# Fetching twenty gather tiles of layer two inside layer one, copying X1T in halves, and spreading the early loads of layer two

### What does this kernel compute?

```python
h = relu(layernorm(x))                                   # layer one
x = x + ((1 + eps) * h + segment_sum(h[src], dst)) @ W + b
h = relu(layernorm(x))                                   # layer two
msg = relu(concat([h[dst], h[src], edge_attr, u[0]]) @ W1.T + b1)
x = x + relu(concat([h, segment_sum(msg, dst), u[0]]) @ W2.T + b2)
```

### What does the change do?

1. The YS ring has 13 slots in place of 8. In layer one, in every second turn from t = 9 on, POOL issues one fetch of a `dst` tile after its XG fetches: 20 fetches, the whole of windows 0 to 4. At the end of layer one it still issues 32, now windows 5 to 12, and in layer two window t + 13 after turn t.
2. The copy from PSUM to X1T is done in two halves of 512 columns; the first starts when the left half of `z` is made, and TensorE turns the left four chunks back when the left half is copied.
3. The loads for the first windows of layer two (`load_window` 0 to 2, `load_h1` 0 to 2, `load_x1t` 0 and 1) are issued between i = 24 and i = 40 of layer one and no longer around its end.

```diff
+DST_FROM, LOAD_FROM = 9, 24
-            Y_SLOTS, E_SLOTS, D_SLOTS = 3, 3, 8
+            Y_SLOTS, E_SLOTS, D_SLOTS = 3, 3, 13
             def fast_sync(sp):
...
-                    if i == NB - 3:
-                        load_window(0)
-                        load_window(1)
-                    if NB - 2 <= i < NB:
-                        load_h1(i - NB + 2)
-                    if i == NB:
-                        load_x1t(0)
-                        load_window(2)
-                load_h1(2)
-                load_x1t(1)
+                    u, what = divmod(i - LOAD_FROM, 6)
+                    if 0 <= u < 3 and what == 0:
+                        load_window(u)
+                    if 0 <= u < 3 and what == 2:
+                        load_h1(u)
+                    if 0 <= u < 2 and what == 4:
+                        load_x1t(u)
             def fast_pool(pool):
+                def fetch_dst(t, c):
+                    nc.gpsimd.indirect_dma_start(
+                        out=YS[:, t % D_SLOTS, c, :], out_offset=None, in_=h1_dram[0:min(t + 2, NB) * SUPER, :],
+                        in_offset=bass.IndirectOffsetOnAxis(ap=PW[:, t, c, 1:2], axis=0))\
+                        .then_inc(ys_in[t % D_SLOTS], 16)
...
                 for t in range(NB):
...
+                    k = (t - DST_FROM) // 2
+                    if (t - DST_FROM) % 2 == 0 and 0 <= k < 4 * (D_SLOTS - 8):
+                        for s in range(S_SLOTS):
+                            pool.wait_ge(h1_stored[s], 16 * len(range(s, k // 4 + 2, S_SLOTS)))
+                        fetch_dst(k // 4, k % 4)
...
-                for t in range(D_SLOTS):
-                    fetch_dst(t)
+                for t in range(D_SLOTS - 8, D_SLOTS):
+                    for c in range(4):
+                        fetch_dst(t, c)
...
             def fast_scalar(act):
...
-                        act.wait_ge(z_made, i + 1)
                         if i >= S_SLOTS:
                             act.wait_ge(x1t_stored[i % S_SLOTS], 16 * (i // S_SLOTS))
-                        nc.scalar.activation(X1T[:, i % S_SLOTS, :], ps[1][:, :], ACT.Identity,
-                                             bias=K[:, C_B0:C_B0 + 1]).then_inc(x1t_ready, 1)
+                        for half in range(2):
+                            act.wait_ge(z_made if half else z_left, i + 1)
+                            at = slice(half * HALF, (half + 1) * HALF)
+                            nc.scalar.activation(X1T[:, i % S_SLOTS, at], ps[1][:, at], ACT.Identity,
+                                                 bias=K[:, C_B0:C_B0 + 1]).then_inc(x1t_ready, 1)
             def fast_tensor(pe):
...
-                        pe.wait_ge(x1t_ready, t + 1)
                         if t >= 2:
                             pe.wait_ge(h1_ready, t - 1)
                         for j in range(CHUNKS):
+                            if j % 4 == 0:
+                                pe.wait_ge(x1t_ready, 2 * t + 1 + j // 4)
...
-                            last = nc.tensor.matmul(ps[1][:, at], w0s[:, :], RT[:, at], start=False, stop=True,
-                                                    skip_group_check=True)
-                        last.then_inc(z_made, 1)
+                            nc.tensor.matmul(ps[1][:, at], w0s[:, :], RT[:, at], start=False, stop=True,
+                                             skip_group_check=True).then_inc(z_made if half else z_left, 1)
```

More of the change, by code:

```diff
@@ L322, in gnn_kernel @@
             rt_right = sem("rt_right")
+            z_left = sem("z_left")
             z_made = sem("z_made")
@@ L404, in fast_sync @@
                     if 0 <= t < NB:
-                        sp.wait_ge(x1t_ready, t + 1)
+                        sp.wait_ge(x1t_ready, 2 * t + 2)
                         sp.dma_start(x1t_dram[:, columns(t)], X1T[:, t % S_SLOTS, :]).then_inc(x1t_stored[t % S_SLOTS], 16)
@@ L440, in fast_pool, with fetch_src @@
             def fast_pool(pool):
+                def fetch_dst(t, c):
[3 more added lines that the diff above has]
+                        .then_inc(ys_in[t % D_SLOTS], 16)
+                def fetch_src(t):
+                    for c in range(TILES):
+                        nc.gpsimd.indirect_dma_start(
+                            out=YG[:, t % E_SLOTS, c, :], out_offset=None, in_=h1_dram,
+                            in_offset=bass.IndirectOffsetOnAxis(ap=PW[:, t, c, 0:1], axis=0))\
+                            .then_inc(yg_in[t % E_SLOTS], 16)
                 for t in range(NB):
@@ L480, in fast_pool @@
                         pool.wait_ge(sel_made, t + 1)
-                        fetch_dst(t + D_SLOTS)
+                        for c in range(4):
+                            fetch_dst(t + D_SLOTS, c)
             def fast_vector(dve):
@@ L714, in fast_tensor @@
                             at = slice(half * HALF, (half + 1) * HALF)
-                            last = nc.tensor.matmul(ps[1][:, at], w0s[:, :], RT[:, at], start=False, stop=True,
-                                                    skip_group_check=True)
-                        last.then_inc(z_made, 1)
+                            nc.tensor.matmul(ps[1][:, at], w0s[:, :], RT[:, at], start=False, stop=True,
+                                             skip_group_check=True).then_inc(z_made if half else z_left, 1)
                 pe.wait_ge(rt_left, NB)
                 pe.wait_ge(rt_right, NB)
-                pe.wait_ge(x1t_ready, NB)
+                pe.wait_ge(x1t_ready, 2 * NB)
                 pe.wait_ge(h1_ready, NB)
```

### Where does the old version spend its time?

One profiled execution on the slowest core, in us unless ns is written; L12 is line 12 of the kernel. 1 busy time (PEld: TensorE's weight loads), 2 busy tenths in 40 slices (PEclk: granted clock), 3 DMA queues, 4 the chain that ended last, 5 costly groups with the idle time before them and its releaser, 6 DMA issues.

```text
span 1021.2 us, 16823 instructions
## 1 busy us (share of the span) xinstructions
PE 932.3 (91%) x4861; PEld 651.6 (64%) x4861; DVE 550.4 (54%) x1653; ACT 635.7 (62%) x1377; POOL 699.7 (69%) x743
## 2 busy tenths in 40 slices
PE   0599999999999999839999999999999999999997
PEld 0366666666666666527676766766667666667674
DVE  3799999999999999512222322232223222223221
ACT  0499999999999999824444544444444444444443
POOL 2777666666666667757777777777777777777710
PEclk9999999999999999959999999999999999999999
DMA  3568888888888887955777777777777777777762
GB/s 113 135 196 246 244 250 245 232 240 241 242 248 234 243 237 243 266 167 146 217 231 247 213 219 249 219 218 229 235 214 209 208 220 227 225 220 208 212 199 104
DMA packets 259740, 221.80 MB, mean 217 GB/s; under 512 B 66220, under 2 KB 229488, under 8 KB 259648
## 3 DMA queue, kind: packets, MB, share of 16 engines
q1 hardware_dynamic: 236464, 175.10, 58.4%
q0 software_dynamic: 22144, 45.40, 15.2%
q10 hardware_dynamic: 1040, 0.22, 0.1%
HBM read 143.56 MB, written 77.07 MB: 216 GB/s over the span
## 4 chain that ended last, share of the span: by engine, by line
PE 40%; POOL 34%; issue 11%; ACT 6%; DMA 4%; DVE 1%; POOLq 0%; ACTq 0%
POOL YG L463 20%; POOL YS L455 13%; PE ps L702 11%; PE ps L715 9%; ACT X1T L644 5%; PE pw L694 5%; PE ps L710 4%; DMA YG<-h_scratch,pair_windows 3%; PE pw L778 2%; PE ps L706 2%; PE ps L756 2%; PE ps L751 1%; POOL XG L446 1%; PE pw L794 1%; ACT H L619 1%
## 5 line engine op out<-in xcount | busy, mean ns | idle before, releaser
L446 POOL DMA_INDIRECT XG<-in_x_dram,pair_windows x245 | 244.2, 997 | 126.3 <-issue 73.5
L463 POOL DMA_INDIRECT YG<-h_scratch,pair_windows x245 | 247.9, 1012 | 80.4 <-issue 71.6
L455 POOL DMA_INDIRECT YS<-h_scratch,pair_windows x196 | 190.6, 973 | 59.6 <-issue 59.6
L588 DVE TENSOR_TENSOR XR<-ZR,XR 128x1024 f32<-128x1024 f32 x49 | 60.0, 1225 | 284.5 <-DMA XR<-x1t_scratch 257.7
L607 ACT ACTIVATE H<-XD,NMR,RX 128x128 f32<-128x128 f32 x392 | 164.3, 522 | 3.1 <-DVE NMR L514 3.1
L654 ACT ACTIVATE ZR<-ps,c_cols 128x1024 f32<-128x1024 f32 x49 | 54.6, 1114 | 166.5 <-PE ps L761 166.5
L619 ACT ACTIVATE H<-pw,NMR,RX 128x128 f32<-128x128 f32 x392 | 142.0, 474 | 1.1 <-DVE NMR L514 1.1
L702 PE MATMUL ps<-OH,HE 128*128 128x368 f32 (+1 forms) x392 | 124.7, 461 | 0.0
L756 PE MATMUL ps<-OH,M 128*128 128x368 f32 (+1 forms) x392 | 124.0, 459 | 0.0
L756 PEld LDWEIGHTS ps<-OH,M 128*128 128x128 f32 x392 | 74.5, 190 | 55.9 <-issue 23.4
L715 PE MATMUL ps<-RT,w0s 128*128 128x512 f32 x196 | 97.4, 618 | 2.6 <-ACT RT L629 0.9
(11 more groups left out here) (94 smaller groups left out, 1568.2 us busy)
## 6 DMA issues: line engine op xcount, KB each, us to landing
XD<-in_x_dram SPq DMA_DIRECT2D x49, 512.0 KB, 4.3
x1t_scratch<-X1T SPq DMA_DIRECT2D x49, 512.0 KB
h_scratch<-H SPq DMA_DIRECT2D x49, 512.0 KB
YD<-h_scratch SPq DMA_DIRECT2D x49, 512.0 KB, 6.1
XR<-x1t_scratch SPq DMA_DIRECT2D x49, 512.0 KB
out_dram<-XR SPq DMA_DIRECT2D x49, 512.0 KB, 7.2
EA<-in_eaT_dram SPq DMA_DIRECT2D x98, 160.0 KB
XG<-in_x_dram,pair_windows POOLq DMA_INDIRECT x245
```

The source lines that it names most:

```text
L446: nc.gpsimd.indirect_dma_start(out=XG[:, t % G_SLOTS, c, :], out_offset=None, in_=x, in_offset=bass.IndirectOffsetOnAxis(ap=PW[:, t, c, 0: ...
L455: nc.gpsimd.indirect_dma_start(out=YS[:, t % D_SLOTS, c, :], out_offset=None, in_=h1_dram[0:min(t + 2, NB) * SUPER, :], in_offset=bass.Ind ...
L463: nc.gpsimd.indirect_dma_start(out=YG[:, t % E_SLOTS, c, :], out_offset=None, in_=h1_dram, in_offset=bass.IndirectOffsetOnAxis(ap=PW[:, t, ...
```

### How long did it take before?

| | before |
|---|---|
| median of 3 runs (lowest to highest) | 1025.91 us (1024.25 to 1028.63) |
| the profiled execution's own time | 1023.2 us |
| its span | 1021.2 us |
| mean granted TensorE clock over the span | 0.987 |
| busy share of the span: PE, DVE, ACT, POOL | 91%, 54%, 62%, 69% |
| last H1 store of layer one ends, first source fetch | 442.72 us, 442.98 us |
| turn of layer one (L715 on the chain at 395.03, next at 403.01) | 7.98 us |
| fetch of YG (L463), of YS (L455), mean of one | 1012 ns, 973 ns |

### What was expected?

It took layer one as a PE-ACT loop with DVE nearly full, and layer two as limited by POOL during nine-tile turns. 2.5 + 1 + 3 = 6.5 us off 1025.9 gave 1019.5 us, 8 in 10 between 1012.5 and 1025.

### Faster or slower?

The edit saved 1.0% of the run time.

| | before | after |
|---|---|---|
| median (lowest to highest) | 1026.46 us (1024.25 to 1028.63, 4 runs) | 1016.02 us (1013.81 to 1018.38, 4 runs) |
| ratio after / before | | 0.9899, 95% interval 0.9864 to 0.9934 |
| profiled execution, own time / span | 1023.2 / 1021.2 us | 1018.38 / 1016.6 us |
| last `z` of layer one starts | 426.93 us | 425.57 us |
| first source fetch of layer two | 442.98 us | 438.27 us |

The kernel is 10.4 us faster, 1.0%. The profiled execution of after is the slowest of its four, and that of before (1023.2 us) is faster than all four timed ones, so the two spans lie only 4.6 us apart. In this pair layer two, from its first source fetch to the end of the span, takes 578.2 and 578.3 us, and the whole difference lies ahead of it.

The account below looks back on a forecast made before the run.

Parts of the forecast that it names:

- the halves: Layer one: X1T copied in two parts fills ACT's idle time, PE stops waiting; 0.05 us for each of 49 turns, 2.5 us.
- shorter last store: Seam between layers: loads that ran beside the last H1 store (6.20 us) have moved ahead; 1 us won.
- the fetches: Layer two: 20 dst fetches moved ahead end POOL's nine-tile turns after turn 35, not 40; 5 x 0.60 = 3.0 us.
- the cap that the prediction put on the halves: Layer one: little can be won, as DVE is busy 98.13 of 100 us, 7.83 us of a 7.98 us turn.
- The rival: Layer one: added fetches slow DVE or delay XG, 0.5 us in 20 turns, X1T split wins nothing; 1032 us; slower: 0.08.

### Why the prediction had the direction and the range right, and where its sum was off

The prediction said 6.5 us faster in three terms: 2.5 us from the halves in layer one, 1 us from a shorter last store, 3 us from the fetches. Measured were 10.4 us (1026.46 to 1016.02 us, ratio 0.9899, interval 0.9864 to 0.9934). **The main cause is the copy to X1T in two halves: with it alone the kernel took 1018.54 against 1024.32 us, ratio 0.993 (0.9905 to 0.9954), which is 7.2 us by the ratio over all runs and 5.8 us between the medians.** Added to the fetches the halves took the ratio from 0.9977 to 0.988, and added to the loads from 0.9987 to 0.9921. The range held although its largest gain was put at about a third of its size: the range was 12.5 us wide, and that width is no merit of the sum.

**The halves: mechanism right, size wrong by nearly three times.** Before, a turn of layer one was a loop of TensorE (PE) and ScalarE (ACT). One turn on the chain of waits of that kernel:

```profile
395.03 2.00 PE ps L715 x4
...
397.05 1.12 ACT X1T L644
...
398.22 1.09 PE pw L694 x8
399.31 2.37 PE ps L702 x8
401.68 0.43 PE ps L706 x4
402.11 0.87 PE ps L710 x8
```

These six and 0.10 us between them are the turn of 7.98 us. TensorE waited 0.36 us a turn for ScalarE's copy, and ScalarE waited 0.36 us a turn for TensorE's `z` (0.33 us in the steady turns). With halves, a copy can start before the whole `z` is there and feeds TensorE while the other half runs. Both waits went, the turn fell from 7.98 to 7.80 us, and with the halves alone the last `z` of layer one started 7.7 us sooner (419.24 for 426.93 us).

The price was more than forecast. The forecast took the 0.61 us of another copy of 512 columns and 0.11 us for the split; one copy of 1.115 us became two of 0.70 us, 0.28 us more in length and 48.3 / 38 - 42.4 / 38 = 0.16 us a turn more of ScalarE's time, as the two overlap. It fitted into ScalarE's idle 0.33 us, and what was left of that, 0.17 us, is the 0.18 us that the turn fell by. Now ScalarE is busy 40.00 of 40 us, and with the halves alone the chain of waits of the steady turns runs through ScalarE alone. ScalarE, and not VectorE, set how far the turn could fall. This is read from the chain and not from the busy share, since ScalarE's instructions of a turn also add up to more than the turn, to 10.2 us.

The failed step is the cap that the prediction put on the halves: 0.05 us a turn, because VectorE is busy 98.13 of 100 us. It took that share as work that has to be done, 7.83 us of a turn of 7.98 us. The turn of 7.80 us is shorter than that, so the share was no floor. The groups of VectorE in 190 to 285 us of the kernel before, with the mean of one instruction in ns behind the busy time:

```profile
L485 DVE BATCH_NORM_STATS2 ST<-pw 128x6 f32<-128x256 f32 x48 | 17.1, 418 | 0.0
L485 DVE BATCH_NORM_STATS2 ST<-XD 128x6 f32<-128x256 f32 x48 | 16.9, 414 | 0.0
L485 DVE BATCH_NORM_STATS2 ST<-XG 128x6 f32<-128x256 f32 x36 | 13.0, 416 | 0.0
L524 DVE TENSOR_SCALAR HE<-XG,ST 128x128 f32<-128x128 f32 x60 | 12.8, 282 | 0.4
L534 DVE TENSOR_SCALAR OH<-iota_n,rel,RX 128x368 f32<-128x368 f32 x24 | 11.2, 465 | 0.0
L534 DVE TENSOR_SCALAR OH<-iota_n,rel,RX 128x336 f32<-128x336 f32 x24 | 10.7, 447 | 0.0
L559 DVE COPY RT<-ps 128x512 f32<-128x512 f32 x12 | 8.3, 692 | 0.6
L534 DVE TENSOR_SCALAR OH<-iota_n,rel,RX 128x224 f32<-128x224 f32 x12 | 4.7, 388 | 0.0
L509 DVE RECIPROCAL RS<-SD 128x22 f32<-128x22 f32 x11 | 3.1, 284 | 0.0
L514 DVE SCALAR_TENSOR_TENSOR NMR<-ST,RX 128x22 f32<-128x22 f32 x12 | 2.2, 183 | 0.4
L511 DVE TENSOR_TENSOR RX<-RS,self_scale 128x22 f32<-128x22 f32 x11 | 2.0, 182 | 0.4
```

A turn has 4, 4 and 3 of the statistics (ST), 5 HE, 2, 2 and 1 one-hots (OH) and one of each other. Their lengths add up to 4 x 418 + 4 x 414 + 3 x 416 + 5 x 282 + 2 x 465 + 2 x 447 + 388 + 692 + 284 + 183 + 182 = 9,539 ns. That is more than the whole turn of 7.98 us, so the records overlap, and the busy time is the time that they cover together. With the halves alone the same instructions add up to 9,600 ns, as long as before, yet cover 39.41 of 40 us of turns of 7.80 us, 7.69 us a turn in place of 7.83: they moved closer together. The chain would have told it: from 190 to 400 us of the kernel before, it is TensorE for 85% and the copy to X1T for 14%, and VectorE is not on it; in the steady turns no engine but POOL waited for VectorE.

The Trainium skill (Perfetto Trace Analysis, Identifying the Most-Contended Engine) calls the busy share of Vector a fair measure of how close one is to the roofline. Here the share stood at 98% and the covered time itself still shrank, from 7.83 to 7.69 us a turn, so as an exact bound it failed, and the measurement decides. The Trainium skill (Perfetto Trace Analysis, Optimizing Scalar/DVE Operations) says that part of an instruction's profiled latency overlaps with the next instruction. The sum of 9.54 us in a turn of 7.98 us agrees.

**The fetches: right.** The forecast was that twenty fetches moved ahead are not worth the 25 us that they take on POOL, but five turns with nine fetches each, 3 us. TensorE became free of POOL five turns sooner, as forecast: in turn 38 in place of 43. With the fetches alone the ratio was 0.9977 (0.996 to 0.9994), 2.4 us; added to the halves they took the ratio from 0.993 to 0.988, and added to the halves with the loads from 0.9921 to 0.9892, which is 5 and 3 us, each known to some 4 us only. From its first source fetch on, layer two took 575.3 to 578.3 us in the four kernels profiled with the fetches and 578.2 to 582.9 us in the four without, 4.0 us less on average. The feared cost in layer one did not come: turns stayed 7.98 us with the fetches alone, and 7.80 us beside the halves.

**The shorter last store: larger than its term, and paid back elsewhere.** The forecast gave 1 us for the last H1 store, beside which loads of layer two had run. The store fell from 6.20 to 3.34 us. But the loads that made way for it now run inside layer one, where turns have become shorter. The share of time that the DMA engines are busy was 0.83 in 290 to 330 us before, and 0.98 with the whole change; there TensorE was busy 35.80 of 40 us against 38.20. The transfers issued by SP (SyncE, which issues these loads and stores one after another), in the kernel before and then in the whole change, each with its start and the time that the issue took:

```profile
301.24 0.38 SPq L369 DMA_DIRECT2D XD<-in_x_dram  x1
302.39 0.34 SPq L406 DMA_DIRECT2D x1t_scratch<-X1T  x1
...
309.23 0.38 SPq L369 DMA_DIRECT2D XD<-in_x_dram  x1
```

```profile
300.72 0.58 SPq L389 DMA_DIRECT2D YD<-h_scratch  x1
301.35 1.35 SPq L371 DMA_DIRECT2D XD<-in_x_dram  x1
302.75 2.98 SPq L408 DMA_DIRECT2D x1t_scratch<-X1T  x1
...
310.48 0.58 SPq L371 DMA_DIRECT2D XD<-in_x_dram  x1
```

Right behind an early load of YD (H1 rows for layer two) the issue of a store takes 2.98 us where it took 0.34, the next XD is issued 9.13 us after the last one in a turn that wants 7.80, and the first of these two XD lands 8.39 us after its issue where 4.3 us was the median before. In a second execution of the whole change that store's issue took 1.20 us, and the next XD was issued 8.12 us after the last one, still later than the turn wants. So XD came late: VectorE waited for it 6.4 us in all (4.8 us in the second execution), and not once with halves and fetches but the loads left in their old place. The last `z` of layer one started at 425.57 us (424.64 us in the second execution), and with the loads in their old place at 418.92 us. That is 5.7 to 6.7 us lost for 3.4 us of store (6.71 to 3.34 us). With the halves and the loads, without fetches, VectorE waited 6.1 us for XD and the last `z` came at 425.29 us too, so the loads do it and not the fetches. They need the shorter turn for it: with the loads alone and turns of 7.98 us VectorE waited for XD once, 1.0 us. The forecast had weighed the loads only at the place that they left, and put their cost in layer one at nothing. Their net effect on the time is too small for the runs to show: alone a ratio of 0.9987 (0.9968 to 1.0006), and the kernel without them 0.988 (0.9854 to 0.9906) against 0.9892 (0.9869 to 0.9916) with them. That full DMA engines are what holds up the issue and the landing is read from the shares; it was not tried by itself.

The rival, that the added fetches slow a VectorE without slack and that the halves win nothing, 1032 us, failed in both parts: with the fetches alone the turns stayed 7.98 us, and the halves won the most.

### What carries over to other kernels?

Ask of the chain of waits, not of the busy share, what limits a stage. Here two engines that waited for each other once a turn were the limit, and a third that was 98% busy only looked full; that the lengths of its instructions added up to more than the turn was the sign that its busy share was no floor. Splitting a hand-over in halves removed the pair of waits at the price of one more instruction, and the gain was the copying engine's idle time less that price: work both out before the run. When loads are moved out of a stage, weigh them where they go, at the pace that the rest of the change gives that stage.

### What was not expected of the hardware?

VectorE's instruction records overlap by so much that 9.54 us of them fit in a turn of 7.98 us, and the time that they cover shrank from 7.83 to 7.69 us a turn with the same instructions. The issue of the X1T store on SP took 0.34 us in each turn from 290 to 330 us before; with the whole change it took 0.67 to 2.98 us there, with the DMA engines busy 0.98 of the time.
